# Three gather buffers in place of two in the neighbour stage of a graph and expert kernel

**Profile.** How to read it: one execution, slowest core, us unless ns; L and a number is a source line. 1 busy time by engine, 2 the same in 40 slices (tenths; PEclk the granted TensorE clock), 3 DMA queues, 4 the chain that set the end, 5 groups by cost and what they waited for, 6 DMA issues and landing times.

```text
span 954.7 us, 28638 instructions
## 1 busy us (share of the span) xinstructions
PE 756.9 (79%) x9223; PEld 680.0 (71%) x9223; DVE 827.6 (87%) x1838; ACT 659.4 (69%) x1767; POOL 576.0 (60%) x667
## 2 busy tenths in 40 slices
PE   1599999999578891454443467999999999999996
PEld 1598998888467781243333246999999999999996
DVE  7899999997699985689788894989898988999886
ACT  4488888886356550664554156888888888888885
POOL 8793222225567777777771004777777777777773
PEclk9799999999799996555555587999999999999999
DMA  8921000012686655555653552322222223333340
GB/s 228 321 96 34 33 33 33 31 34 65 212 263 204 174 165 165 175 184 165 199 170 115 24 4 57 90 85 86 86 86 83 82 88 90 90 90 87 82 76 10
DMA packets 79230, 104.91 MB, mean 110 GB/s; under 512 B 22609, under 2 KB 64554, under 8 KB 79010
## 3 DMA queue, kind: packets, MB, share of 16 engines
q0 software_dynamic: 21408, 54.87, 20.8%
q1 hardware_dynamic: 57730, 48.76, 18.5%
HBM read 63.16 MB, written 44.01 MB: 112 GB/s over the span
## 4 chain that ended last, share of the span: by engine, by line
PE 41%; DVE 23%; issue 17%; POOL 13%; DMA 3%; DVEq 1%; ACT 0%; SPq 0%; POOLq 0%; ACTq 0%
PE bank L1068 18%; PE bank L1082 17%; POOL arena L572 10%; DVE arena L1167 3%; POOL arena L560 3%; PE bank L1036 3%; DVE arena L1184 2%; PE bank L859 2%; DVE arena L1310 1%; PE bank L882 1%; DMA arena<-key_rows,cid 1%; DVE arena L1180 1%; DVE arena L1172 1%; DVE bst L1128 1%; DVE big L1476 1%
## 5 line engine op out<-in xcount | busy, mean ns | idle before, releaser
L576 POOL DMA_INDIRECT arena<-tok_rows,gidx x125 | 138.1, 1105 | 107.4 <-DVE gidx L1491 69.4
L1068 PE MATMUL bank<-arena,w1s 128*128 128x128 f16 x3000 | 190.3, 220 | 3.4 <-issue 3.3
L1082 PE MATMUL bank<-w2s,arena 128*128 x1500 | 184.0, 273 | 0.7 <-DVE arena L1502 0.7
L1068 PEld LDWEIGHTS bank<-arena,w1s 128*128 x3000 | 178.6, 99 | 8.2 <-issue 5.9
L587 POOL DMA_INDIRECT out<-arena,gidx x125 | 131.5, 1052 | 68.6 <-issue 48.3
L822 ACT ACTIVATE arena<-bank,b1s 128x128 f32<-128x128 f32 x500 | 142.6, 368 | 36.3 <-PE bank L1068 35.0
L1082 PEld LDWEIGHTS bank<-w2s,arena 128*128 128x128 f16 x1500 | 141.5, 98 | 15.1 <-DVE arena L1502 0.9
L882 PE MATMUL bank<-wgs,arena 128*128 128x256 f16 x1176 | 146.9, 277 | 0.0
L882 PEld LDWEIGHTS bank<-wgs,arena 128*128 128x128 f16 x1176 | 117.0, 99 | 20.6
L572 POOL DMA_INDIRECT arena<-agg_rows,gat x98 | 107.2, 1094 | 31.6 <-issue 29.5
L560 POOL DMA_INDIRECT arena<-key_rows,cid x98 | 95.7, 976 | 44.2 <-issue 28.8
(11 more groups left out here) (231 smaller groups left out, 1518.6 us busy)
## 6 DMA issues: line engine op xcount, KB each, us to landing
agg_rows<-arena SPq DMA_DIRECT2D x49, 256.0 KB, 2.4
tok_rows<-arena SPq DMA_DIRECT2D x13, 896.0 KB, 4.6
big<-x SPq DMA_DIRECT2D x4, 1792.0 KB, 15.3
arena<-w SPq DMA_DIRECT2D x16, 256.0 KB, 4.4
big<-x SPq DMA_DIRECT2D x7, 512.0 KB, 6.5
arena<-tok_rows,gidx POOLq DMA_INDIRECT x125
out<-arena,gidx POOLq DMA_INDIRECT x125, 2.7
arena<-key_rows,cid POOLq DMA_INDIRECT x98, 3.2
```

The costliest lines, as they stand in the source:

```text
L576: gp.indirect_dma_start(xg[:, j % DEPTH, :], None, tok_rows, bass.IndirectOffsetOnAxis(gidx[:, j:j + 1], 0)).then_inc(xg_full[j % DEPTH], 16)
L1068: last = mm(bank[2 + u % 2][:, at:at + P], parts[x, w, c, f], a[:, u % 4, c * P:(c + 1) * P], start=(n == 0), stop=(n == 5))
L1082: last = mm(to, a[:, u % 4, at:at + P], parts[x, w, c], start=(n == 0), stop=(n == 5))
```

**Starting point.**

| | before |
|---|---|
| time, median of 3 runs | 954.43 us (952.9 to 957.21) |
| the profiled execution's own time | 956.45 us |
| its span | 954.7 us |
| busy in the span: TensorE matmul | 756.9 us (79%) |
| VectorE | 827.6 us (87%) |
| ScalarE | 659.4 us (69%) |
| GpSimd | 576.0 us (60%) |
| the 98 gathers of the neighbour stage, GpSimd busy | 107.2 us, 1094 ns each in the mean |
| idle time of GpSimd just before them | 31.6 us |
| share of these gathers in the chain that ended last | 10% of the span |

**Computes.**

```python
# graph layer: of the edges into a node the last one in the list wins
agg = jnp.zeros_like(x).at[dst].set(x[src])      # x here: layernorm of the input
h = jnp.concatenate((x, agg), axis=-1)
x = x_in + h @ W.T + b
# expert layer on layernorm(x): router over 8 experts, top 2, weights normed
out = tokens
for e in range(8):
    h = gelu(tokens @ w1[e] + b1[e])
    out = out + combine[:, e:e + 1] * (h @ w2[e] + b2[e])
x = x + out
```

**Modification.** The number of buffers becomes a constant, three instead of two. GpSimd may then begin a piece when the piece three before it has been added. There are three semaphores for full buffers instead of two, and the buffers that lie behind `pg` in `arena` move up by 7,168 bytes per partition.

```diff
+NPG = 3
...
 def gathered(n):
-    return 16 * sum(PIECES[k][1] for k in range(n % 2, n + 1, 2))
+    return 16 * sum(PIECES[k][1] for k in range(n % NPG, n + 1, NPG))
...
-        pg = two.take([P, 2, B, D], f32)
+        pg = two.take([P, NPG, B, D], f32)
...
-        pg_full = [sem("pg_full0"), sem("pg_full1")]
+        pg_full = [sem(f"pg_full{k}") for k in range(NPG)]
...
-                if n >= 2:
-                    pool.wait_ge(pg_used, n - 1)
+                if n >= NPG:
+                    pool.wait_ge(pg_used, n - NPG + 1)
                 for s in range(more):
                     t = first + s
-                    gp.indirect_dma_start(pg[:, n % 2, s, :], None, agg_rows,
-                                          bass.IndirectOffsetOnAxis(gat[:, t:t + 1], 0)).then_inc(pg_full[n % 2], 16)
+                    gp.indirect_dma_start(pg[:, n % NPG, s, :], None, agg_rows,
+                                          bass.IndirectOffsetOnAxis(gat[:, t:t + 1], 0)).then_inc(pg_full[n % NPG], 16)
...
-                dve.wait_ge(pg_full[n % 2], gathered(n))
-                step(ve.tensor_tensor(xs[:, of, :], xs[:, of, :], pg[:, n % 2, 0:more, :], ALU.add))
+                dve.wait_ge(pg_full[n % NPG], gathered(n))
+                step(ve.tensor_tensor(xs[:, of, :], xs[:, of, :], pg[:, n % NPG, 0:more, :], ALU.add))
```

**Predicted.** GpSimd's gathers were taken to set the stage's pace, with the buffer wait off the path that sets the end. The sum was 954.4 - 0 = 954.4 us, 8 in 10 between 951.5 and 957.5 us.

**Effect.** The edit hardly moved the run time (+0.17%).

The kernel with three buffers takes 955.85 us (median of 42 runs, 953.48 to 960.43), the kernel before 954.44 us (42 runs, 952.21 to 957.99). The ratio is 1.0017, 95% interval 1.0009 to 1.0025: slower by 0.9 to 2.4 us, a little but clear of noise.

What follows compares the result with a forecast made beforehand.

Steps and rivals of the forecast that it cites:

- GpSimd sets the pace of the neighbour stage: Neighbour gathers: stage runs at GpSimd's pace, about 1.25 us from gather start to gather start; VectorE mostly waits.
- one wait of 2.1 us at its end: GpSimd's last piece, three tiles, waits for the add of the piece two before; a third buffer removes these 2.1 us.
- 0.3 us ahead of each gather: GpSimd's other idle time in the gathers, put down to issue; claimed to stay however many buffers there are.
- the held gather: First of the last three gathers: the three go on at about 499.9 instead of 501.65, end about 503.0 instead of 505.1.
- that wait lies off the path: VectorE's last add, at 520.33, waits for no transfer; removed on the path 0 us, off it 2.1 us.
- nothing but a moved address for the buffers behind: The change's added cost: only later buffers' addresses move, with no time added to the sum.
- strongest way to slower: Three earlier gathers cost VectorE's add and statistics 0.95 us plus 0.3 us each: 3.8 us later; slower by over 0.5%: 0.06.

**Why the prediction was right about the stage and wrong about the cost.**

The kernel with three buffers is slower by 0.17% (interval 0.09% to 0.25%, 0.9 to 2.4 us). The main cause is the third landing semaphore, a counter that the gathers of the neighbour stage raise when their rows have landed: with three of them in turn, GpSimd starts the first gather of the next stage 2.10 us after its index list is written, in place of 0.85 us, and 1.25 us is 0.13% of the run. That gap was 2.10 to 2.11 us in all six profiled executions with three such semaphores and 0.85 to 0.86 us in all five with two. With two buffers and three semaphores the kernel took 1.0016 (1.0002 to 1.0030) of the time before; with three buffers and two semaphores, and the old waits, 0.9989 (0.9973 to 1.0005).

Point by point:

- Predicted: GpSimd sets the pace of the neighbour stage, and a buffer more can only give back one wait of 2.1 us at its end. Right, but the gain is smaller than that. The wait is gone, and the rest of the idle time, 0.3 us ahead of each gather, stayed (29.9 us in total, 29.5 before). By its own rows the prediction could have had at most 1.8 us (the held gather going on at 499.85 in place of 501.65 us, the last ending at 503.3 and not 503.0), since the 0.3 us of issue stay. The last gather started 136.0 instead of 137.6 us after the first, and of these 1.6 us most is scatter: in the six other executions in which GpSimd ran at most two pieces ahead it was 136.2 to 136.6 us, in the three others with three pieces ahead 135.7 to 136.3 us. Nor is the wait in every execution: of the seven with two pieces ahead three show it (1.9 to 2.1 us), while in four the gather ahead of it ran beside VectorE's add, took 2.61 to 2.79 us in place of 0.94, and left nothing to wait for.
- Predicted: that wait lies off the path, because VectorE adds the last piece much later without waiting for a transfer. Right. The last add starts 153.1 us after the first gather against 153.8 us; over the other runs it was 152.1 to 152.8 us with three landing semaphores and 152.2 to 152.5 us with two, so that no difference belongs to the change.
- Predicted: the change adds nothing but a moved address for the buffers behind. This is the step that failed. For the address no cost shows: moved alone, it left the gap at 0.86 us and the time at 1.0005 (0.9990 to 1.0019). But the diff also adds a third landing semaphore, visible in its lines, and the sum had no term for it. It costs 1.25 us at the first gather of the following stage, on the path: TensorE's first work on tokens began 5.04 us after the list instead of 3.77 us.
- Predicted as the strongest way to slower: the earlier gathers make VectorE's add and statistics longer, 958.2 us. Not seen. In the trace after the change the add beside a gather still takes 2.02 us (2.10 us at most in any run); it is the gather that grows, from 0.94 to 1.77 us beside the add at 496.48 us. That happens with two buffers too (2.52 us beside the add at 489.21 us in the trace before). The Trainium skill, DMA: Bandwidth & Descriptors, section SWDGE vs HWDGE vs iDMA, says that GpSimd writes its descriptors into on-chip rings, and that VectorE can lock it out of that memory in one of its modes; the trace agrees as far as GpSimd is the one that gives way; in which mode the add ran, no run here shows.
- Predicted: 954.4 us, 951.5 to 957.5 us, and 0.89 for a change within 0.5%. The measured 955.85 us lies within, but the range is that of the scatter of single runs, and the missing term is smaller than it: that the number fits is luck and no merit of the sum. What was forecast is no change, and the kernel is slower by 1.4 us between the medians, clear of noise.

What the delay is not: it is not the missing wait instruction (with one put back the gap stayed 2.11 us; with one taken from the kernel before it stayed 0.86 us), not the gathers' running a piece further ahead (with the old waits 2.10 us), not the numbers that the semaphores have (a spare one taken ahead of the later ones: 0.85 us; the third one taken behind all others: 2.11 us), and not the store for which GpSimd also waits there, which landed some 13 us before the list was done.

Through what a third landing semaphore delays a gather some 70 us after its last use stays open; no run here shows it. Nor was it tried whether it is the number of semaphores, which of them the last pieces report on, or the counts that they reach (736 and 832 with two, 496 to 560 with three). Long idle times put down to issue stand elsewhere too, with two semaphores as with three (1.71 us ahead of one gather of the stage before and 1.45 us ahead of one store of the last stage, in both traces), and are as little explained. Nor do the runs settle whether the change costs anything beside the gap: its 0.13% lies inside the measured interval, but the kernel with the third semaphore taken behind all others took 1.0034 (1.0021 to 1.0047), more than the gap explains. As a cross-check over the eleven profiled executions, the time from index list to end averages 381.4 us in the five with two landing semaphores and 382.7 us in the six with three (single ones 380.6 to 384.8 us); and the ratios average 1.0016 over the six measurements with three, and 1.0000 over the four altered kernels with two.

**What to carry to other kernels.**

Count what one more buffer in turn brings along besides the buffer: here the only term that was seen to reach the end was the landing semaphore, not the memory, the addresses or the wait it removed. A wait that one trace shows need not be there in the next execution. Ask first whether the wait is on the path, and then whether what is added touches the next stage's first transfer; a difference of 0.1% is found by comparing the same interval in two traces, event to event, since whole spans scatter by more than that. Where the waits keep at most two pieces under way, two landing semaphores are enough for three buffers, but then GpSimd runs no further ahead than with two buffers. The Trainium skill, DMA: Bandwidth & Descriptors, section Why a DMA increments its semaphore by 16 and not by 1, asks for one semaphore per slot in flight; the run with three buffers and two semaphores keeps to that by its waits (a slot being the buffer of one piece), and no run here puts two pieces under way on one.

**What the runs showed of the hardware that was not expected.**

- Which semaphores GpSimd's gathers report on is not free: 1.25 us, once, at the first gather after a pause of some 70 us, as soon as the 98 gathers before it turned over three semaphores instead of two. The first eight gathers of tokens, each with a semaphore of its own, start 1.25 us apart (573.44, 574.69, 575.94 us; 1.48 us ahead of the eighth) with no such delay between them. That the delay equals this distance may be chance.
- The delay is repeated to a hundredth of a microsecond from one execution to another and from chip to chip, while the whole time scatters by several microseconds.
- Where a gather of GpSimd (0.94 us alone) runs beside VectorE's add of 128x1792 numbers, the gather gives way: it took up to 2.79 us, and the add 2.02 or 2.03 us. The other way round it was seen twice, and small: beside gathers that kept to 0.95 us, one add took 2.06 and one 2.10 us.
